# One merged K, V and Q stage, and eight quantiser units moved under attention

### What is the reference?

```python
q = (query @ wq).reshape(bs, sq, 32, 128).transpose((0, 2, 1, 3))     # query = layernorm(x)
k = (key @ wk).reshape(bs, sk, 8, 1, 128)                             # key = value = context
v = (value @ wv).reshape(bs, sk, 8, 1, 128)
...
q = _apply_rope(q, curr_seq_pos)
k = _apply_rope(k, curr_seq_pos)
raw = jnp.einsum('bhqd,bhkd->bhqk', q, k) / scale
attn = jax.nn.softmax(raw + mask, axis=-1)
out = jnp.einsum('bhqk,bhkd->bhqd', attn, v)
return out.transpose((0, 2, 1, 3)).reshape(bs, sq, 32 * 128) @ wo
...
absmax = jnp.max(jnp.abs(flat), axis=1, keepdims=True)                # flat: blocks of 64
idx = jnp.searchsorted(bounds, flat / jnp.where(absmax == 0, 1.0, absmax))
dq = NF4_CODE[idx] * absmax
```

### What does the change do?

One stage `front_stage` replaces `n0`, `pq`, `c0`, both `pk` and both `v`. It is written out as a list of 128 tiles in the order K, V of batch 0, K, V of batch 1, Q, with the 48 half transposes of context and normed x between them, four PSUM buffers in turn for all of them, and the transposed halves in one buffer. Normed x is made on the way, from rows of x loaded twice; X itself is loaded in the output stage. The class `Spread` lays 24 quantiser units (one of them half as wide) over these tiles by weights, and eight over attention's steps, at most one of the 15 pairs in a step. In attention the quantiser's Relu output lies in SBUF. Attention's loops are written out, so that its 256 steps are straight code. Its first K, Q and V are loaded at tile 100 of the front (`Handover`). The two stages that only cleared semaphores go; GpSimd clears them in attention and in the router. The first pass of the output stage is taken out of its loop.

```diff
+    def load_early_sync(self, sp, n, s, parts, width=D):
+        if n >= 2:
+            sp.wait_ge(self.stepped.sem, (n + 1) * NS4)
...
-def clear_stage(nc):
-    with nc.Block() as block:
-        @block.sync
-        def _(sp):
-            for s in spent:
-                sp.sem_clear(s)
+def retired():
+    old = list(spent)
     spent.clear()
+    return old
+class Spread:
...
+        total = units * NS4
+        edge, run, whole = [0], 0.0, float(sum(weights))
+        for w in weights:
+            run += w
+            edge.append(int(total * run / whole + 1e-6))
+        edge[-1] = total
+        slots = len(weights) + lag + sync_lag + 1
+        self.units, self.slots = units, slots
+        self.steps, self.maxes, self.norms, self.finishes, self.loads, self.stores = (
+            [[] for _ in range(slots)] for _ in range(6))
...
+def front_stage(nc, ident, sharp, x, context, wq, wk, wv, tables, q_d, k_d, v_d, rows, units, handover):
...
+        ORDER = [("turn", m, half) for m in range(4) for half in range(2)] + [("tile", 0, 0)]
+        ORDER += [("turn", m, half) for m in range(4, 8) for half in range(2)]
+        for n in range(1, 128):
+            ORDER.append(("tile", n, 0))
+            if 24 <= n < 32 or 56 <= n < 64:
+                ORDER += [("turn", n - 16 if n < 32 else n - 40, half) for half in range(2)]
+        NT = 128
+        def is_value(n):
+            return 16 <= n < 32 or 48 <= n < 64
...
+        split_at = {}
+        for g in range(2, 48):
+            split_at[{8: 18, 9: 20, 16: 50, 17: 52}.get(g, first_tile(g) - 2)] = g
+        V_SPLIT = {2: 0, 5: 1, 8: 2, 11: 3, 17: 4, 19: 5, 21: 6, 23: 7}
+        COUNT_AT = {33 + 2 * t: t for t in range(TT)}
...
+        def weight(kind, n):
+            if kind == "turn":
+                return 0.0
+            if n < 2:
+                return 0.3 * n
+            w = 4.3 if is_value(n) else 3.2
+            if n in V_SPLIT and n < 16 or n in COUNT_AT:
+                w -= 1.0
+            if 24 <= n < 32:
+                w -= 0.4
+            if 56 <= n < 64:
+                w -= 1.1
+            return w
+        plan = Spread(len(units), [weight(kind, n) for kind, n, _ in ORDER])
+        slot_of = {(kind, n, half): q for q, (kind, n, half) in enumerate(ORDER)}
+        parts = [sum(len(units[v][0]) for v in range(u % 2, u, 2)) for u in range(len(units))]
+        def freed(q):
+            kind, n, half = ORDER[q]
+            if kind == "turn":
+                return t_lo, 2 * n + half + 1
+            if is_value(n):
+                return v_copied, value(n) + 1
+            return rotated, rotation(n) + 1
...
+            for q in range(plan.slots):
+                kind, n, half = ORDER[q] if q < len(ORDER) else ("tile", NT + q - len(ORDER), 0)
+                if kind == "tile":
+                    for r in ROW_AT.get(n, []):
+                        if r >= 11:
+                            load_row(r)
+                    if n + 2 in split_at:
+                        load_head(split_at[n + 2])
...
+                for u in plan.stores[q]:
+                    nf.store_sync(sp, u, u % 2, units[u][1], units[u][2])
+                for u in plan.loads[q]:
+                    load_unit(u)
+                if kind == "tile" and 1 <= n <= NT:
+                    store_tile(n - 1)
+                if kind == "tile" and n == 100:
+                    sp.wait_ge(turned, 48)
+                    for s in range(4):
+                        sp.wait_ge(stored[s], 16 * (96 // 4))
+                    handover.load(sp)
...
+            for q, (kind, n, half) in enumerate(ORDER):
+                if q in (1, 5):
+                    high(q // 4)
+                if kind == "turn":
+                    turn_high(q, n, half)
+                else:
...
+                for u, j in plan.steps[q]:
+                    nf.above_scalar(act, u, u % 2, [j], units[u][2])
+                if kind == "tile":
+                    copy(q, n)
...
+            for q, (kind, n, half) in enumerate(ORDER):
+                if kind == "turn":
+                    turn_low(q, n, half)
+                    continue
...
+                for u, j in plan.steps[q]:
+                    nf.step_vector(dve, u, u % 2, [j], parts[u], units[u][2])
+                    if j == 8 and u + 1 < len(units):
+                        nf.max_vector(dve, u + 1, (u + 1) % 2, parts[u + 1], units[u + 1][2], len(units[u + 1][0]))
+                if not is_value(n):
+                    rotate(q, n)
...
+            def project(q, n):
+                g, j = head_of(n), n % 2
+                if j == 0:
+                    pe.wait_ge(lo_out, g + 1)
+                if n in (0, 1, 32, 33, 64, 65):
+                    pe.wait_ge(t_lo, n // 32 * 16 + 8 + 8 * j)
+                for c in range(DC):
+                    last = split_matmul(pe, acc[:, q % 4], (wh[:, g % 2, c, :], wl[:, g % 2, c, :]),
+                                        [y[:, c, j * 512:(j + 1) * 512] for y in xc], c == 0, c == DC - 1)
+                last.then_inc(tiles, 1)
...
+            for q, (kind, n, half) in enumerate(ORDER):
+                if q >= 4:
+                    pe.wait_ge(*freed(q - 4))
+                if kind == "turn":
+                    turn(q, n, half)
+                elif is_value(n):
+                    mix_values(q, n)
+                else:
+                    project(q, n)
...
+    def load(self, sp):
+        q_d, k_d, v_d = self.src
+        sp.dma_start(self.kraw, k_d[0, 0]).then_inc(self.k_in, 16)
+        sp.dma_start(self.qraw[:, 0], q_d[0][:, 0:SQ]).then_inc(self.q_in0, 16)
+        sp.dma_start(self.vraw, v_d[0].rearrange("t p n -> p t n")[:, :, 0:DH]).then_inc(self.v_in, 16)
...
         def program(eng, do_step):
-            for n in range(LEAD):
-                do_step(0, 0, n)
-            for b in range(B):
-                with eng.Fori(0, PASSES - 1) as i:
-                    for n in range(LEAD, NS + LEAD):
-                        do_step(b, i, n)
-                for n in range(LEAD, NS + LEAD):
-                    do_step(b, PASSES - 1, n)
+            for n in range(ALL + LEAD):
+                do_step(n)
+        nf = Nf4(tools, sharp)
+        plan = Spread(len(units), [n >= 4 for n in range(ALL - 4)], sync_lag=6)
+        def planned(table, n):
+            return table[n] if n < plan.slots else []
...
+                for u in planned(plan.stores, n):
+                    nf.store_sync(sp, u, u % 2, units[u][1])
+                for u in planned(plan.loads, n):
+                    nf.load_early_sync(sp, u, u % 2, units[u][0])
+            nf.open_sync(sp)
...
+            def do_step(n):
+                for kind, x in fetches(n):
+                    fetch(kind, x)
+                if exists(n - 2):
+                    turn_high(n - 2)
+                if exists(n):
+                    exponentials(n)
+                if (n - COPY_LAG) % QT == 0 and exists(n - COPY_LAG):
+                    copy_out((n - COPY_LAG) // QT)
+                for u, j in planned(plan.steps, n):
+                    nf.above_scalar(act, u, u % 2, [j])
...
+            def do_step(n):
+                if exists(n):
+                    mask_and_min(n)
+                if (n - INV_LAG) % QT == 0 and exists(n - INV_LAG):
+                    invert((n - INV_LAG) // QT)
+                if exists(n - 2):
+                    turn_low(n - 2)
+                if n == 2:
+                    nf.max_vector(dve, 0, 0, 0)
+                for u, j in planned(plan.steps, n):
+                    nf.step_vector(dve, u, u % 2, [j], u // 2)
+                    if j == 8 and u + 1 < len(units):
+                        nf.max_vector(dve, u + 1, (u + 1) % 2, (u + 1) // 2)
...
+            def load_x(t):
+                sp.dma_start(X[:, t, :], x.rearrange("b (t p) d -> (b t) p d", p=P)[t]).then_inc(x_in[t], 16)
             for r in range(2):
                 load(0, 0, r)
             nf.load_sync(sp, 0, 0, [unit_src(0, 0)])
             for r in range(2, GRP):
+                load_x(r - 2)
                 load(0, 0, r)
+            for t in range(GRP - 2, TT):
+                load_x(t)
...
+                        if isinstance(i, int) and i == s == n == 0:
+                            dve.wait_ge(x_in[t], 16)
...
+    first_o = 5
+    ready = first_o + HQ // GRP
+    early = [([unit(w3_rows, k)], [unit(dq3_rows, k)], D) for k in range(WHOLE)]
+    early += [([rest(w3_rows)], [rest(dq3_rows)], D // 2)]
+    early += [([unit(w[j], k)], [unit(dq[j], k)], D) for k in range(first_o) for j in range(2)]
+    AT = 8
...
-        X = ctx.enter_context(nc.sbuf_tensor("X", [P, TT, D], F32))
...
-            xT = [c.enter_context(nc.sbuf_tensor(f"xT_{n}", [P, DC, T], F32R)) for n in ("h", "l")]
-            norm_stage(nc, "n0", X, ident, xT=xT, x=x)
-            project_stage(nc, "pq", xT, wq, HQ, lambda h: q_d[bass.ds(h, 1)].rearrange("a p n -> p (a n)"),
```

(238 more changed lines are left out.)

618 lines of the change are left out of this document (238 added, 380 removed).

### What does the profiler show before the change?

How to read it: one execution, slowest core, us unless ns; L and a number is a source line. 1 busy time by engine, 2 the same in 40 slices (tenths; PEclk the granted TensorE clock), 3 DMA queues, 4 the chain that set the end, 5 groups by cost and what they waited for, 6 DMA issues and landing times. The chain is left out here.

```text
span 3452.5 us, 45501 instructions
## 1 busy us (share of the span) xinstructions
PE 3017.7 (87%) x14144; PEld 2431.6 (70%) x14144; DVE 2626.0 (76%) x3696; ACT 2140.3 (62%) x2742; POOL 996.1 (29%) x611
## 2 busy tenths in 40 slices
PE   5888858688769999999999799995656999999999
PEld 4777647566558888888888677764325777777787
DVE  7999969779756777667776699996574788888753
ACT  4777747567657777777777588873142565655531
POOL 3777736226112222222222255440000111111100
PEclk8999979899889999999999899996577999999999
DMA  3333432342332222222212333320022221212211
GB/s 110 127 115 112 136 129 97 116 146 91 125 122 68 80 67 79 68 80 67 78 66 67 134 121 129 116 97 19 7 91 68 68 67 61 85 61 68 75 49 52
DMA packets 181644, 303.56 MB, mean 88 GB/s; under 512 B 14848, under 2 KB 101888, under 8 KB 181504
## 3 DMA queue, kind: packets, MB, share of 16 engines
q1 hardware_dynamic: 181504, 301.94, 26.4%
HBM read 213.42 MB, written 88.47 MB: 87 GB/s over the span
## 5 line engine op out<-in xcount | busy, mean ns | idle before, releaser
L962 ACT ACTIVATE at_pth<-at_t 128x512 fp32r<-128x512 f32 x512 | 278.5, 595 | 245.1 <-PE at_t L1052 245.0
L998 DVE CUSTOM_DVE_ANT_0 at_sc<-at_s,at_mk 128x1024 f32<-128x1024 f32 x256 | 313.0, 1223 | 93.0 <-issue 92.7
L205 ACT ACTIVATE ff_nf_above<-ff_nf_raw,sharp 128x1024 f32<-128x1024 f32 x255 | 291.8, 1148 | 95.6 <-DVE ff_nf_val L220 72.8
L1013 DVE TENSOR_TENSOR at_ptl<-at_t,at_pth 128x512 fp32r<-128x512 f32 x512 | 327.6, 681 | 5.2 <-ACT at_pth L962 5.1
L205 ACT ACTIVATE pq_nf_above<-pq_nf_raw,sharp 128x1024 f32<-128x1024 f32 x240 | 263.1, 1113 | 99.3 <-DVE pq_nf_val L220 83.9
L220 DVE SCALAR_TENSOR_TENSOR ff_nf_val<-ff_nf_above,ff_nf_val 128x1024 f32<-128x1024 f32 x238 | 303.6, 1276 | 20.3 <-ACT ff_nf_above L205 18.6
L205 ACT ACTIVATE ou_nf_above<-ou_nf_raw,sharp 128x1024 f32<-128x1024 f32 x240 | 267.4, 1118 | 80.0 <-DVE ou_nf_val L220 62.5
L952 ACT ACTIVATE at_pr<-at_sc,at_low 128x1024 f32<-128x1024 f32 x256 | 295.1, 1153 | 0.6 <-DVE at_inv L1003 0.4
L117 PE MATMUL ff_g<-yT_h,ff_guh 128*128 128x512 f32 x704 | 286.5, 407 | 0.0
L220 DVE SCALAR_TENSOR_TENSOR pq_nf_val<-pq_nf_above,pq_nf_val 128x1024 f32<-128x1024 f32 x224 | 274.3, 1224 | 8.6
L220 DVE SCALAR_TENSOR_TENSOR ou_nf_val<-ou_nf_above,ou_nf_val 128x1024 f32<-128x1024 f32 x224 | 273.2, 1220 | 5.8
(11 more groups left out here) (211 smaller groups left out, 7823.3 us busy)
## 6 DMA issues: line engine op xcount, KB each, us to landing
ff_raw<-dq SPq DMA_DIRECT2D x63, 512.0 KB, 4.0
pq_raw<-in_L_xattn_wq SPq DMA_DIRECT2D x32, 512.0 KB, 5.1
q_d<-pq_res SPq DMA_DIRECT2D x32, 512.0 KB, 2.6
at_qraw<-q_d SPq DMA_DIRECT2D x64, 256.0 KB, 2.8
at_inv_row<-r_d SPq DMA_DIRECT2D x64, 256.0 KB, 3.5
o_d<-at_ot SPq DMA_DIRECT2D x64, 256.0 KB, 2.0
ou_oraw<-o_d SPq DMA_DIRECT2D x32, 512.0 KB, 4.0
ou_wraw<-in_L_xattn_wo SPq DMA_DIRECT2D x32, 512.0 KB, 4.2
```

The lines of the kernel that those rows point to most:

```text
L205: act.activation(self.above[:, (s + j) % 2, 0:width], self.raw[:, s, 0:width], ACT.Relu, bias=self.sharp[:, j:j + 1], scale=SHARP).then_in ...
L962: act.activation(pt[0][:, h % 2, j * HALF:(j + 1) * HALF, (n % QT) * P:(n % QT + 1) * P], t_ps[:, j], ACT.Copy).then_inc(t_hi.sem, 1)
L998: dve.tensor_tensor_reduce(sc[:, n % 2], s_ps[:, n % 2], mk[:, bb * QT + n % QT], -1.0, -NEG, ALU.add, ALU.min, low[:, n % 2:n % 2 + 1]).t ...
L1013: dve.tensor_tensor(pt[1][sl], t_ps[:, j], f32(pt[0][sl]), ALU.subtract).then_inc(t_lo.sem, 1)
```

### How fast was the old version?

| what | us |
|---|---|
| time before, median of three | 3459.49 |
| the profiled execution, its time | 3454.41 |
| its span in the trace | 3452.5 |
| first matmul of `pq` | 49.5 |
| first matmul of the first `pk` | 509.9 |
| first matmul of attention's scores | 1004.8 |
| first matmul of `ou` | 1951.4 |
| first matmul of `ff` | 2634.7 |
| TensorE busy in the span | 3017.7 (87%) |
| VectorE busy in the span | 2626.0 (76%) |
| ScalarE busy in the span | 2140.3 (62%) |

### What did the forecast say?

VectorE was taken to bound the Q stage, TensorE attention and, after the change, the front. 3459 - 237 (front) + 22 (attention) + 5 (X loads) - 5 (clearing stages) = 3244 us; predicted 3240 us, 3195 to 3310 us in 8 of 10 cases.

### Faster or slower?

The kernel now needs 5.6% less time.

The kernel after takes 3259.68 us (median of four runs, 3250.19 to 3265.32 us), the kernel before 3452.59 us beside it (median of four runs; with three of them it had been 3459.49 us). The ratio is 0.944, with a 95% interval of 0.940 to 0.948: 193 us, or 5.6%, less. In the profiled execution the span went from 3452.5 to 3254.1 us.

The account below looks back on a forecast made before the run.

Parts of the forecast that it names:

- The front: Merged K, V and Q stage: TensorE becomes the limit, VectorE close behind; attention's first score near 768 us, 237 us less.
- Attention: Attention stage: eight units fit on average over the 3.61 us step, but some steps stretch behind a Relu: plus 22 us.
- The ends: Output stage start and removed semaphore stages: loads of X cost about 5 us, the cleared-away stages give back about 5 us.
- The rival: Attention: 120 added steps each delay the next mask, over 2 us each, 250 us in all; end near 3475 us; slower: 0.03.

### Why the prediction came out as it did

The kernel became 193 us faster (3452.6 to 3259.7 us), inside the range of 3195 to 3310 us that was forecast around 3240 us. The main cause is the front: the K, V and Q projections, which had taken 1004.8 us until attention's first score, take 761.0 us. There VectorE, loaded with the quantiser, had been the busiest engine, at 406 of 425 us in the Q stage and at 78 to 87% in the four stages of K and V, and two things relieved it. With all 32 units kept in the merged stage the kernel took 3367.6 us, so the merge is worth 86 us. That front ended at 918.2 us: VectorE's idle time in it fell from 172 us (1004 less 832 us busy, summed over the windows of the stages before) to 102 us, and its work from 832 to 816 us. The run doesn't part the barriers from the other things that came with the merge, such as products that start at 22 us instead of 49.5 us. Moving eight units under attention took 157 us more from the front, about what it took from VectorE's work there (816 to 660 us), down to where TensorE is busy 720 of 727 us, and cost attention 52.5 us (955.7 to 1008.2 us). That it was VectorE's share of the units that held the front, and not ScalarE's or GpSimd's, follows from the busy times (803, 648 and 480 of 876 us with 32 units), not from a run. TensorE's clock also rose, from a granted 0.94 in the front with 32 units to 0.99 with 24; no run shows what that gave by itself.

The time came within 20 us of the forecast partly by luck: attention lost 40 us more than its term, while the front gained 7 us more than its own, and the stages behind attention gained 17 us in the profiled execution, most of it by the router's clock, which nothing in the change explains.

**The front (forecast: TensorE becomes the limit, first score near 768 us): right.** TensorE's work was put at 721 us and was 726.6 us, VectorE's at 660 us and was 660.1 us, each summed over the windows up to the first score. The first score came at 761.0 us. Of the barriers, the one that the forecast named, ahead of attention, is still there: TensorE idles 14 us at it, where it had been 26 us. The 5.44 us per tile of 24 matmuls, read from matmuls that start every 0.2267 us in attention before, held. The Trainium skill ("TensorE: Matmul & The Clock Gate", section "Wait — 56ns, not 53.3ns?") has 215.7 ns from start to start for back-to-back matmuls of 512 columns at 2.4 GHz. The trace shows 227 ns here, where each matmul has a weight load of its own, and the measurement decides.

**Attention (forecast: the units fit on average, plus 22 us): right in kind, too small by 40 us.** This is the term of the sum that was mis-sized. It lost 61.6 us, in three parts:

- About 46 us because VectorE stood before the Relu. ScalarE did the Relu at the end of a step, after the exponential, and VectorE was to add its result in the same step, ahead of the next step's mask. It waited 150.1 us before 112 adds, the mask and the low halves came late, and TensorE's transposes waited for them in 47 places between the first and the last product with V, 29.9 us in all; the rest lies in instructions that took longer around such a pause (1.16 us for eight transposes behind one instead of 1.03 us). With the add put one step later, and not an instruction less, the wait was 0.0 us and the stretch from the first to the last product with V fell from 964.9 to 919.5 us; with the units left out it was 919.3 us. The added work by itself, VectorE at 83% and ScalarE at 81% of attention, therefore cost at most a few us: TensorE still waited 2.2 us for it in that stretch (0.2 us without the units), and the near equality of 919.5 and 919.3 us is in part chance, as the single steps were not equally long (see the third part). The Trainium skill has the mechanism ("Vector Engine (DVE) Microarchitecture Reference", section "Instruction fetch and dispatch (NX sequencer)"): the sequencer waits for an instruction's semaphore before it reads its opcode, in a loop over one instruction after the other. The trace agrees: the mask, whose last score matmul began at 1301.28 us, began at 1304.28 us, behind the add; nothing overtook the waiting add.
- About 8 us in the start of attention, from the first score to the first product with V: 22.6 us before, 30.6 us after; 30.1 us with the adds one step later; without units in attention 20.2 us, and 23.6 us where all 32 were in the front. The load of the second head's Q is issued behind the mask and the first two units' loads, and landed late (13.4 us in the median of three, where such a load takes 2.7 us over the whole kernel). ScalarE stood 5.8 us before it with its exponentials behind, and TensorE idled 6.3 us and then 3.4 us; with the units left out it idled 0.7 and 2.5 us. The granted clock of these starts was 0.68 with the units and 0.90 without. That the units cause the longer start is shown by these runs; that it is through the order of the loads is read from the trace, not tested by a run.
- 6 to 8 us because the steps themselves got longer, 3.65 instead of 3.61 us: from the first to the last product with V written-out attention without units took 919.2 us, the same with the loops and their own first loads put back 912.9 us, the kernel before 911.0 us. The forecast had kept 3.61 us as the floor and had no such term. It came with the written-out code, but that code can also run at 3.61 us (the last section shows it), so what makes the step longer is open.

**The ends (forecast: X's loads plus 5 us, no clearing stages minus 5 us): right in the sum, though the profiled execution gained 17 us.** The output stage took 409.6 us from its first to its last product, where it had taken 401.8 us: 8 us lost, for which the forecast had 5 us for the loads of X; no run parts those loads from the rest. The barrier without the clearing stage gave back 6 us: from the last sum of the quantised product to the start of the last layer-norm statistic it was 16.3 us before and 10.1 us after. 12 us more came from the router, which no line of the change makes shorter: its mixing products began over 54.7 instead of 67.0 us, as TensorE ran part of them at the higher clock in the profiled execution (granted clock 0.73 from 2232 to 2290 us after, 0.50 from 2409 to 2477 us before). In the four other kernels that were run, with the same router, they began over 62 to 67 us. With the units left out of attention, and with the adds one step later, the code behind attention is that of the kernel after, and output stage, router and quantised product took 684.1 and 684.2 us, as the kernel before had (683.3 us). So the change itself gains next to nothing there, as forecast, and most of the 17 us is the router's clock in the profiled execution of the kernel after. The products of the router by tile, before and after (xcount, then the duration in ns as min/median/max, then first and last start):

```profile
L1329 PE MATMUL ro_m<-ro_eb,ro_wT x32: 1057/1057/1217, 2409.4 to 2476.4; 64*128 64x512 f32 x32
```

```profile
L1488 PE MATMUL ro_m<-ro_eb,ro_wT x32: 589/875/1217, 2232.3 to 2287.0; 64*128 64x512 f32 x32
```

**The rival (each added step makes VectorE miss the next mask, plus 250 us): the mechanism was there, its price was not.** VectorE did start the mask late behind an add. But it cost 0.4 us per added step (46 us over 120), not 2 us: VectorE waited in 112 steps and TensorE only in 47. That the two score buffers and the two-step lag of the transposes took up the rest fits the code; no run varied them.

### What carries over to other kernels?

When work is moved under a stage that another engine bounds, look at the order in each queue as well as at the sum of busy time: an instruction that waits for a result of the same step holds everything behind it. Take the result one step later, so that the wait is over when its turn comes. And when the stage that was relieved reaches the next engine's limit, as the front did at 720 of 727 us, there is little left to gain there by moving still more: 7 us of idle time and the gap ahead of attention.

### What was not expected of the hardware?

- The same 20 matmuls and transposes of an attention step, with TensorE busy throughout, took either 3.61 or 3.65 us. In loops, in the kernel before and with the loops put back, a step took 3.61 us; written out and without units it took 3.65 us (1300.86 to 1304.51 us from transposes to transposes). A window without units and one of the loops of the kernel before, at a granted clock of 1.00 in both:

```profile
800.00:1680.00 880.00, 880.00 (x4827) 743.17 (x4826) 602.10 (x1328) 620.62 (x1114) 222.19 (x149) 1.00 0.24 76
```

```profile
1050.00:1900.00 850.00, 850.00 (x4705) 724.48 (x4705) 595.41 (x1294) 622.32 (x1087) 218.37 (x146) 1.00 0.22 72
```

  That is 5.485 and 5.535 instructions of TensorE per us. Straight code alone doesn't decide it. In the run with the adds one step later, all of it straight code, steps took mostly 3.65 us in the first third of attention and mostly 3.61 us behind it, with the units present in both parts. Two pairs of its transposes:

```profile
949.80 1.04 PE L1196 MATMUL at_t<-ident,at_pr 128*128 128x128 f32 x8
953.44 1.03 PE L1196 MATMUL at_t<-ident,at_pr 128*128 128x128 f32 x8
```

```profile
1500.05 1.03 PE L1196 MATMUL at_t<-ident,at_pr 128*128 128x128 f32 x8
1503.66 1.03 PE L1196 MATMUL at_t<-ident,at_pr 128*128 128x128 f32 x8
```

  What sets a step to one or the other is open.
- After the 13 us gap ahead of attention the matmuls started every 0.43 us (761.60, 762.02, 762.45 us), until the granted clock rose from 1.2 to 2.4 GHz and they started every 0.23 us; the first transposes behind the 6.28 us wait took 1.94 us for eight instead of 1.03 us, at a granted clock of 0.51 (777 to 788 us).
